# The values' bias added by TensorE in the projection banks, and the values' low parts made through a negated identity

**Profiler page.** How to read it: one execution, slowest core, us unless ns; L and a number is a source line. 1 busy time by engine, 2 the same in 40 slices (tenths; PEclk the granted TensorE clock), 3 DMA queues, 4 the chain that set the end, 5 groups by cost and what they waited for, 6 DMA issues and landing times. The chain is left out here.

```text
span 2077.3 us, 59269 instructions
## 1 busy us (share of the span) xinstructions
PE 1784.9 (86%) x24326; PEld 1222.4 (59%) x24326; DVE 1736.8 (84%) x2331; ACT 1341.5 (65%) x1933; POOL 858.9 (41%) x842
## 2 busy tenths in 40 slices
PE   3799999999999999999999999999962159999886
PEld 2567667666767766676667667667741024444442
DVE  6699999999899999999989999999973956666664
ACT  5478778877877887788778778777763332222222
POOL 5033333733372265328215533721242015666665
PEclk9999999999999999999999999999985579999998
DMA  5313324553553355255425443533413445556675
GB/s 186 110 43 87 107 62 86 118 142 60 125 134 97 70 124 139 54 110 135 119 60 130 114 97 82 122 101 67 92 38 98 147 144 168 174 186 203 215 229 168
DMA packets 205999, 246.30 MB, mean 119 GB/s; under 512 B 93668, under 2 KB 134628, under 8 KB 205728
## 3 DMA queue, kind: packets, MB, share of 16 engines
q1 hardware_dynamic: 165904, 146.43, 25.9%
q0 software_dynamic: 37952, 95.47, 18.1%
q10 hardware_dynamic: 1872, 0.55, 0.1%
HBM read 137.66 MB, written 70.79 MB: 100 GB/s over the span
## 5 line engine op out<-in xcount | busy, mean ns | idle before, releaser
L877 DVE TENSOR_TENSOR a_p_low<-a_p 128x1024 f16<-128x1024 f32 (+1 forms) x896 | 1094.7, 1247 | 89.3 <-ACT a_p L707 79.9
L707 ACT ACTIVATE a_p<-ps_s 128x1024 f32<-128x1024 f32 (+1 forms) x896 | 860.4, 965 | 281.9 <-PE ps_s L504 276.4
L504 PE MATMUL ps_s<-a_q_stack,a_k_stack 96*128 96x512 f16 (+1 forms) x1664 | 513.2, 383 | 13.0 <-ACT a_p L707 11.8
L630 PE MATMUL ps_o<-a_v,a_p 128*128 128x65 f16 (+1 forms) x6656 | 447.2, 194 | 43.2 <-ACT a_o_sums L735 19.8
L630 PE MATMUL ps_o<-a_v,a_p_low 128*128 128x65 f16 (+1 forms) x6656 | 446.7, 194 | 0.0
L630 PEld LDWEIGHTS ps_o<-a_v,a_p 128*128 128x128 bf16 (+1 forms) x6656 | 351.5, 98 | 143.3 <-DVE a_p_low L877 55.7
L541 PEld LDWEIGHTS ps_p<-wkv,a_ctx 128*128 128x128 f16 x4992 | 320.4, 98 | 143.2 <-DVE a_v L892 38.3
L541 PE MATMUL ps_p<-wkv,a_ctx 128*128 128x128 f16 x4992 | 364.6, 220 | 28.1 <-DVE a_v L892 26.7
L523 PE MATMUL ps_p<-a_ctx,wkv 128*128 128x384 f16 (+2 forms) x1536 | 350.8, 335 | 0.0
L630 PEld LDWEIGHTS ps_o<-a_v,a_p_low 128*128 128x128 f16 (+1 forms) x6656 | 317.4, 98 | 0.0
L523 PEld LDWEIGHTS ps_p<-a_ctx,wkv 128*128 128x128 f16 x1536 | 148.7, 98 | 141.2 <-issue 5.3
(11 more groups left out here) (242 smaller groups left out, 2013.7 us busy)
## 6 DMA issues: line engine op xcount, KB each, us to landing
a_k_stack<-a_k_parts SPq DMA_DIRECT2D x378, 80.0 KB, 2.1
d_ys<-f_y SPq DMA_DIRECT2D x71, 256.0 KB
a_ctx_raw<-in_ctx_dram POOLq DMA_DIRECT2D x64, 192.0 KB, 3.5
a_q_stack<-d_q_t SPq DMA_DIRECT2D x96, 128.0 KB, 4.0
a_xm<-in_x_dram SPq DMA_DIRECT2D x8, 1024.0 KB, 5.9
a_ctx_raw<-in_ctx_dram POOLq DMA_DIRECT2D x32, 256.0 KB, 4.2
d_q_t<-a_q_parts SPq DMA_DIRECT2D x32, 256.0 KB, 2.9
d_q_full<-a_xm SPq DMA_DIRECT2D x32, 256.0 KB, 2.8
```

The costliest lines, as they stand in the source:

```text
L504: mm = pe.matmul(t["ps_s"][s % 2][0:r, n * N:(n + 1) * N], t["k_stack"][v % 2][0:TERMS * DH, j, kt * P:kt * P + r], t["q_stack"][v % 2][0: ...
L630: mm = pe.matmul(t["ps_o"][:, q * VC:(q + 1) * VC], part[0:r, n * N + q * P:n * N + (q + 1) * P], val, start=(g == 0 and n == 0 and low == ...
L707: act.activation(t["p"][s % NP][0:r, 0:len(tiles) * N], t["ps_s"][s % 2][0:r, 0:len(tiles) * N], ACT.Exp, scale=float(DH) ** -0.5 / WSCALE ...
L877: dve.tensor_tensor(t["p_low"][s % NP][0:r, 0:n], full, high, ALU.subtract).then_inc(lows, 1)
```

**Starting point.**

- time, median of 3 runs: 2087.43 us (2085.69 to 2090.32)
- the profiled execution: time, span: 2078.97 us, 2077.3 us
- busy over the span: TensorE, VectorE, ScalarE, GpSimd: 86%, 84%, 65%, 41%
- granted TensorE clock, mean: 0.953
- VectorE, `p_low` (L877): 896 instructions, 1094.7 us
- ScalarE, exponentials (L707): 896 instructions, 860.4 us
- GpSimd, first and second pass over outputs (L1102, L1104): 32 each, 66.3 and 63.5 us

**Reference program.**

```python
x = x + _L0_xattn_ref(_layernorm(x), ctx_2048, wq, bq, wkv, bkv, wp, bp)   # x: 8 x 512 x 512, ctx: 8 x 1601 x 512
x = x + _L0_ffn_ref(_layernorm(x), w_gate, wi_0, wi_1, wo)

def _L0_xattn_ref(x, cond, wq, bq, wkv, bkv, wp, bp):
    q = _qdq(x) @ _qdq(wq).T + bq
    kv = cond @ wkv.T + bkv
    k, v = jnp.split(kv, 2, axis=-1)                     # 16 heads of 32 columns
    attn = softmax(einsum('bnhd,bmhd->bhnm', q, k) / sqrt(32))
    o = einsum('bhnm,bmhd->bnhd', attn, v)
    return _qdq(o) @ _qdq(wp).T + bp
```

**Change tried.** For every value job TensorE ends the accumulation with one more matmul of the bank's width: 33 rows of ones times the bias row, of which row 0 is the high part and row 32 the low part. GpSimd's third pass over the outputs is gone. For the value jobs of all units but the first, the low part is no longer VectorE's subtraction: TensorE multiplies the high part by a negated identity and accumulates it into the bank, three slots after the job's end, and ScalarE copies the rest out one slot later, which frees the bank. The plan holds those banks two slots longer, admits an extra job only where later jobs find a bank, and puts the query rounding and projection of the later batches three slots earlier.

```diff
+CUT = 3
+BV_LOW = 32
+HOLD = 6
+CUT_KINDS = ("v",)
...
+def is_cut(job):
+
+    return job[0] in CUT_KINDS and job[1] >= 1
...
-                    self.put(name, b, m, at + d + (36 + 12 * m if main else 21 + m))
+                    self.put(name, b, m, at + d + (33 + 12 * m if main else 21 + m))
...
-                self.put("q_project", b, kb, at + (85 + 6 * kb if main else FIRST_QUERIES[kb]))
+                self.put("q_project", b, kb, at + (82 + 6 * kb if main else FIRST_QUERIES[kb]))
...
+            if is_cut(job):
+                self.put(job[0] + "_cut", job[1], job[2], s + CUT)
+                self.put(job[0] + "_rest", job[1], job[2], s + CUT + 1)
...
+        def room_left(s):
+
+            after = sorted(free_from)[1:] + [s + 4]
+            for at in [at for at in starts if s < at <= s + 12]:
+                after.sort()
+                if after[0] > at:
+                    return False
+                after[0] = at + HOLD
+            return True
...
-                    start(job, self.end[job] + (3 if inside else 2))
+                    start(job, self.end[job] + (CUT + 2 if is_cut(job) else 3 if inside else 2))
...
-            while waiting and min(free_from) <= s and (not inside or alone_until <= s):
+            while waiting and min(free_from) <= s and (not inside or alone_until <= s and room_left(s)):
...
-                               t["wkv"][:, w_part, c, c0:c0 + P], start=(m == 0), stop=(m == TERMS * CC - 1))
+                               t["wkv"][:, w_part, c, c0:c0 + P], start=(n == 0 and m == 0), stop=False,
+                               skip_group_check=True)
                 if n == len(RANGE_TILES[r]) - 1 and m == TERMS * CC - 1:
-                    mm.then_inc(projected, 1)
...
+                    row = t["bv_parts"][:, u % NBLK * P:(u % NBLK + 1) * P]
+                    pe.matmul(bank(job)[:, 0:(n + 1) * P], t["bv_ones"][:, :],
+                              row[:, None, :].to_broadcast([BV_LOW + 1, n + 1, P]), start=False, stop=True,
+                              skip_group_check=True).then_inc(projected, 1)
+
+            def cut_highs(job):
+
+                kind, u, r = job
+                pe.wait_ge(highs, high_of(kind, u, r))
...
+                    high = t["v"][u % 2][:, tiles[0]:tiles[-1] + 1, :, :].rearrange("p t h c -> p (t h) c")[:, :, 0:DH]
+                    mm = pe.matmul(bank(job)[:, 0:len(tiles) * P], t["minus"][:, :], high, start=False, stop=True,
+                                   skip_group_check=True)
+                mm.then_inc(cut, 1)
...
                 if LAG <= s < LAST + LAG:
                     do_values(s - LAG)
+                for kind in ("k", "v"):
+                    for u, r in plan.at(kind + "_cut", s):
+                        cut_highs((kind, u, r))
...
+            def rest(job):
...
+                act.wait_ge(cut, cut_jobs.index(job) + 1)
...
+                    act.copy(t["v"][u % 2][:, tiles[0]:tiles[-1] + 1, :, :].rearrange("p t h c -> p (t h) c")[:, :, DH:2 * DH],
+                             bank(job)[:, 0:len(tiles) * P].rearrange("p (t d) -> p t d", d=DH)).then_inc(freed(job), 1)
...
                 for u, r in plan.at("v_ends", s):
-                    values_low(u, r)
+                    if not is_cut(("v", u, r)):
+                        values_low(u, r)
...
-                out_done(pool.tensor_tensor(heads, heads, t["o_inv"][:, v, :, :, None].to_broadcast([P, HB, QT, DH]),
-                                            ALU.mult))
-                pool.tensor_tensor(out, out, t["bv_row"][:, None, kb * P:(kb + 1) * P].to_broadcast([P, QT, P]),
-                                   ALU.add).then_inc(out_ready, 1)
+                pool.tensor_tensor(heads, heads, t["o_inv"][:, v, :, :, None].to_broadcast([P, HB, QT, DH]),
+                                   ALU.mult).then_inc(out_ready, 1)
```

More of the change, by code:

```diff
@@ L234, in __init__ @@
             self.put(job[0] + "_ends", job[1], job[2], s + 1)
+            if is_cut(job):
+                self.put(job[0] + "_cut", job[1], job[2], s + CUT)
+                self.put(job[0] + "_rest", job[1], job[2], s + CUT + 1)
             if job[0] == "k" and job[2] >= 2:
-                self.put("stack", job[1], job[2] - 2, s + 3)
+                self.put("stack", job[1], job[2] - 2, s + (CUT + 2 if is_cut(job) else 3))
         for v in range(UNITS):
@@ L260, in start @@
             free_from[n] = until
+        starts = sorted(s for s, work in slices.items() for job, m in work if m == 0)
+        def room_left(s):
[6 more added lines that the diff above has]
+            return True
         for s in range(FIRST, END):
@@ L327, in attention_pass @@
         kv_in_v, q_first_rooted = sem("a_kv_in_v"), sem("a_q_first_rooted")
+        bv_cleared, bv_high, bv_split = sem("a_bv_cleared"), sem("a_bv_high"), sem("a_bv_split")
+        negated, cut = sem("a_negated"), sem("a_cut")
+        cut_jobs = [(kind[0], u, r) for s in range(FIRST, END) for kind in ("k_cut", "v_cut") for u, r in plan.at(kind, s)]
         kv_raw = t["p"]
@@ L541, in project_values @@
                 mm = pe.matmul(bank(job)[:, n * P:(n + 1) * P], t["ctx"][:, x_part, c, kt * P:(kt + 1) * P],
-                               t["wkv"][:, w_part, c, c0:c0 + P], start=(m == 0), stop=(m == TERMS * CC - 1))
+                               t["wkv"][:, w_part, c, c0:c0 + P], start=(n == 0 and m == 0), stop=False,
+                               skip_group_check=True)
                 if n == len(RANGE_TILES[r]) - 1 and m == TERMS * CC - 1:
-                    mm.then_inc(projected, 1)
+                    if u == 0 and r == 0:
+                        pe.wait_ge(bv_cleared, 2)
+                        pe.wait_ge(bv_split, 1)
+                    row = t["bv_parts"][:, u % NBLK * P:(u % NBLK + 1) * P]
[5 more added lines that the diff above has]
+                pe.wait_ge(highs, high_of(kind, u, r))
+                if job == cut_jobs[0]:
+                    pe.wait_ge(negated, 1)
+                tiles, a, e = RANGE_TILES[r], KEY_CUTS[r], KEY_CUTS[r + 1]
+                if kind == "k":
+                    mm = pe.matmul(bank(job)[:, 0:e - a], t["minus"][:, :], t["k_parts"][:, 0, a:e], start=False, stop=True,
+                                   skip_group_check=True)
+                else:
+                    high = t["v"][u % 2][:, tiles[0]:tiles[-1] + 1, :, :].rearrange("p t h c -> p (t h) c")[:, :, 0:DH]
+                    mm = pe.matmul(bank(job)[:, 0:len(tiles) * P], t["minus"][:, :], high, start=False, stop=True,
+                                   skip_group_check=True)
+                mm.then_inc(cut, 1)
             def turn_outputs(job):
@@ L728, in values_high @@
                          bank(("v", u, r))[:, 0:len(tiles) * P].rearrange("p (t d) -> p t d", d=DH)).then_inc(highs, 1)
+            def rest(job):
+                kind, u, r = job
+                tiles, a, e = RANGE_TILES[r], KEY_CUTS[r], KEY_CUTS[r + 1]
+                act.wait_ge(cut, cut_jobs.index(job) + 1)
+                if kind == "k":
+                    act.activation(t["k_parts"][:, 1, a:e], bank(job)[:, 0:e - a], ACT.Identity,
+                                   bias=t["bk"][:, u % NBLK:u % NBLK + 1]).then_inc(freed(job), 1)
+                else:
+                    act.copy(t["v"][u % 2][:, tiles[0]:tiles[-1] + 1, :, :].rearrange("p t h c -> p (t h) c")[:, :, DH:2 * DH],
+                             bank(job)[:, 0:len(tiles) * P].rearrange("p (t d) -> p t d", d=DH)).then_inc(freed(job), 1)
             def copy_out(head):
@@ L764, in _ @@
                 act.dma_start(t["bq"][:, :], t["bq_in"].rearrange("(k p) -> p k", p=P)).then_inc(biases_in, 16)
+            act.wait_ge(bv_cleared, 1)
+            for n in range(2):
+                act.dma_start(t["bv_raw"][n * BV_LOW:n * BV_LOW + 1, :], t["bkv"][C:2 * C][None, :]).then_inc(biases_in, 16)
             act.dma_start(t["gate_raw"][:, :, :], t["w_gate"].rearrange("(c p) e -> p c e", p=P)).then_inc(biases_in, 16)
@@ L770, in _ @@
                     split_high(1)
-                    act.dma_start(t["bv_row"][:, :], t["bkv"][C:2 * C][None, :].to_broadcast([P, C])).then_inc(rows_in, 16)
                     act.dma_start(t["bp_row"][:, :], t["bp"][None, :].to_broadcast([P, C])).then_inc(rows_in, 16)
@@ L786, in _ @@
                     values_high(u, r)
+                for kind in ("k", "v"):
+                    for u, r in plan.at(kind + "_rest", s):
+                        rest((kind, u, r))
                 for b, n in plan.at("context", s):
@@ L906, in _ @@
             dve.memset(t["ctx"][:, :, :, M:KT * P], 0.0).then_inc(padded, 1)
+            dve.memset(t["bv_raw"][:, :], 0.0).then_inc(bv_cleared, 1)
+            dve.memset(t["bv_ones"][:, :], 1.0).then_inc(bv_cleared, 1)
             dve.memset(t["unround"][:, :], -ROUND)
             dve.memset(t["toround"][:, :], ROUND)
```

(21 more changed lines are left out.)

**Estimate beforehand.** The prediction took TensorE as the one limit, at 990 per 1000: -14 us over 1400 us of attention, -16 with the last unit's pass, and the start perhaps giving back 4, so 2075 us, range 2055 to 2103 us.

**Effect.** Run time went up by 1.1%.

The changed kernel took 2109.77 us (median of 6 runs, 2108.64 to 2113.68) against 2086.84 us for the kernel before (6 runs, 2083.49 to 2090.97): a ratio of 1.0111, with a 95% interval of 1.0096 to 1.0127. It is 1.1% slower, 23 us, where 2075 us was forecast. The profiled execution took 2113.8 us, its span is 2112.1 us, and the mean granted clock is 0.956. It lies 4 us over its median, and the profiled execution of the kernel before (2078.97 us) 8 us under its own, so the two traces stand 35 us apart where the medians stand 23 us apart.

A forecast was written before the change was run, and what follows sets the result against it.

The forecast's parts named there:

- Two matmuls for each value job cost 0.436 ns a column, 31 us per 1000: In the attention, TensorE's added matmuls: 2 x 1664 columns a unit, 1.45 us a unit, 31 us per 1000 at 21 units.
- TensorE's idle time shrinks from 61 to about 20 us per 1000: In the attention, with VectorE below its own limit, TensorE's idle time was to fall from 61 to some 20 us per 1000.
- VectorE's load: In the attention, VectorE's work was to fall from 950 to about 895 us per 1000.
- VectorE's other passes get slightly quicker: In the attention, VectorE's remaining passes were to quicken while GpSimd does less: under 10 us per 1000, an estimate.
- The value banks no longer wait for VectorE: In the attention, value banks were to stop waiting for VectorE, part of TensorE's idle time falling from 61 to some 20.
- TensorE becomes the one limit: In the attention, TensorE's work was to rise from 939 to about 970 per 1000 and alone set the pace, 990 per 1000.
- The other way to end: In the attention, ScalarE makes TensorE wait as VectorE did: 1015 per 1000, kernel about 2105 us; chance of slower 0.25.
- 2 us back behind the last unit: Behind the last unit, removing GpSimd's pass was to give back about 2 us.
- 4 us off the gain at the start: At the kernel's start, up to 4 us of the gain might be given back.

**Why the prediction was wrong.**

The forecast was 2075 us (2055 to 2103); 2109.8 us was measured, 1.11% slower than before. The main cause is the form of the new bias matmul. With 33 rows it makes TensorE pause before and after it, 0.20 us for each of 128. With the same matmul fed by 128 rows, and nothing else altered, the ratio to the kernel before fell from 1.0111 to 1.0015 (0.9999 to 1.0032), so the pauses are worth 0.96%, 20 us of the 23.

A second cause ate what the change should have brought: the plan that came with it costs 0.85% (18 us) when it is put alone into the kernel before. The prediction had a term for neither.

Step by step:

- *Two matmuls for each value job cost 0.436 ns a column, 31 us per 1000.* TensorE's time in columns rose about as forecast, by 42 us over the 30 units from the second to the last. (The Trainium skill, page "TensorE: Matmul & The Clock Gate", section "Wait — 56ns, not 53.3ns?", gives the distance of starts at 2.4 GHz as 55.6 ns for 128 columns and 215.7 ns for 512; this trace agrees, with 56 and 215 ns.) The step that failed is that a matmul costs its columns and nothing else. The price of a column was read between matmuls of 128 rows, and the bias matmul has 33. The distance of the starts around it is 151 ns before (56 with 128 rows) and, at 384 columns, 265 ns behind (163 with 128 rows). The term lacks 23 us. With 33 rows the weight load of the bias matmul, and that of the matmul behind it, start only 4 ns before their matmuls, where loads between other shapes start 1 to 2 ns (medians) after the start of the matmul before. The Trainium skill, page "TensorEngine Tiling (Array Packing)", section "Key Properties", states that changing the tiling mode drains TensorE, and its section "Available Configurations" lists row tilings of 128, 64 and 32 rows. The traces agree as far as they go, if a matmul of 33 rows is such a change, which no run shows directly: matmuls of 96 and 65 rows stand beside ones of 128 in every unit with no such pause (215 ns from a 96-row score matmul of 512 columns to the next of 128 rows, 56 ns from one of 128 rows and 128 columns to one of 65 rows), and the one of 33 rows has it on both sides. Where between 33 and 65 rows it begins was not tried.
- *TensorE's idle time shrinks from 61 to about 20 us per 1000, since VectorE no longer runs at its limit.* This term was mis-sized. It stood for 57 us over the attention. With GpSimd's third pass left out and VectorE's low parts of the values cut to 32 columns, and nothing added, the kernel got 24 us faster; that takes 33 of VectorE's 49 us per 1000 away, so it is not the whole relief. In the changed kernel VectorE's load fell as forecast, from 937 to 874 us per 1000 (400 to 1400 us). But not much of the wait went with the load: with a third of the work left in the value banks, TensorE still waited 14.3 us per 1000 for them (25.6 before), and it waited longer for ScalarE's copies of the sums (16.5 for 9.9). My reading, argued from the order of the programs and not tested, is that the short step that frees a bank stands in VectorE's order behind passes of 1.2 us, so that it is late whatever it costs itself.
- *VectorE's other passes get slightly quicker while GpSimd does less, under 10 us per 1000.* They did, by about that: a full-size `p_low` pass took 1304 ns on average instead of 1327, 12 us per 1000.
- *The value banks no longer wait for VectorE.* So it was, but they are held two slots longer, and the prediction took the plan for neutral, without a reason. The plan alone, put into the kernel before, raised the waits for key banks from 11.1 to 42.4 us per 1000, and TensorE's time at 1.2 GHz, between the second and the last unit, from 24 to 61 us.
- *TensorE becomes the one limit.* Not by its columns. With both added matmuls at 32 columns (35 us less to stream, 128 rows) the kernel took 1.0027 of the time of before, against 1.0015 with the full columns and 128 rows. In the two traces, which stand further apart than the medians, the freed time turned into 27 us more of waits and 20 us more loss at half clock.
- *The other way to end: the waits only change their owner and the kernel takes about 2105 us.* The time was near and ScalarE was the wrong suspect. TensorE waited 5.6 us per 1000 for banks freed by its new copies, and the exponentials' own wait for TensorE still stood at 168 us per 1000.
- *2 us back behind the last unit, 4 us off the gain at the start.* The 2 us don't show in a difference of 23 us. The second unit began 0.7 us later (122.4 and 123.1 us in the two traces).

One thing added at a time gives the account that adds up. The plan alone stands at 1.0085. With the values' low parts made by TensorE and ScalarE as well, the bias still on GpSimd, it is 1.0034; with the bias matmul too, fed by 128 rows, 1.0015; with 33 rows 1.0111. So all that the change does besides the plan and the 33 rows is worth about -0.70%, 15 us, by subtraction; no kernel has it without the plan. The sum of the forecast came to 12 us, and that it is so near is luck: it set 57 us of idle time given back against 43 us of columns, and the runs bear out neither, with 24 us for most of the relief, and nothing to see when 35 us of columns went. It was not tried which of the plan's three changes (longer held banks, the rule for extra jobs, the three slots) makes its 18 us.

**What to carry to other kernels.**

Read what an added matmul costs from the distance of the starts on both sides of it, and keep its row count like its neighbours': rows of zeros up to 128 cost nothing here, 33 rows cost 0.20 us each time. Price the plan on its own when a change hands out buffers in another way; a bank that is held longer is paid for by the jobs of the other kind. When two engines are both about 94% busy, don't count their idle time as lost to the other's mean load: take the work away in a run and see how much of the wait goes with it.

**What the runs showed of the hardware.**

- A matmul of 33 rows between matmuls of 128 adds about 95 ns before itself and 102 ns behind, at 384 and at 512 columns alike, while its own busy time in the profile is the same 0.33 us; the profile of the matmuls puts no idle time there. The trace does show it in the weight loads: the one of the 33-row matmul starts 147 ns after the start of the matmul before, where it is 2 ns with 128 rows.
- VectorE's full-size `p_low` passes are shorter where GpSimd's third pass over the outputs is left out: 1296 to 1319 ns on average in the five kernels without it, 1327 to 1336 ns in the three with it (400 to 1400 us).
- TensorE's clock in the attention was granted at 2.4 GHz, with drops to 1.2 GHz of 3.4 to 6.8 us. Between the second and the last unit they came to 3 us in the kernel with 128 rows and full columns, 14 us after, 24 us before, 48 us with the matmuls at 32 columns and 61 us with the plan alone. Shortly before each of these 34 drops TensorE had stood still for 1.8 to 5.6 us at one stop: 2.1 to 3.0 us before the three drops of the changed kernel, 2.4 to 5.6 us before the fourteen of the plan alone. Others of its stops of over 1.5 us had no drop behind them (13 of 20 in the kernel before). What alone brings a drop was not tried.
